# Layer 2: u half a step sooner on VectorE, and the queue's spreads and store of B and C at other steps

**Profile.** How to read it: one execution, slowest core, us unless ns; L and a number is a source line. 1 busy time by engine, 2 the same in 40 slices (tenths; PEclk the granted TensorE clock), 3 DMA queues, 4 the chain that set the end, 5 groups by cost and what they waited for, 6 DMA issues and landing times.

```text
span 3185.4 us, 40495 instructions
## 1 busy us (share of the span) xinstructions
PE 2970.0 (93%) x12544; PEld 1711.4 (54%) x12544; DVE 2802.9 (88%) x2272; ACT 2457.5 (77%) x2784; POOL 1125.7 (35%) x872
## 2 busy tenths in 40 slices
PE   4999999999999999999999999999999999999865
PEld 4655555555555555555655555545555555555422
DVE  7999999999999999993039999999999999999987
ACT  5899999999999999996457666666666676666642
POOL 2421221222222122123014444444445444444554
PEclk7999999999999999999999999999999999999977
DMA  7588777887877877785577776677677777777621
GB/s 225 155 252 247 240 236 237 256 248 237 255 236 245 249 235 241 230 261 174 183 251 271 264 272 255 254 288 259 245 267 279 261 273 265 264 263 259 218 104 72
DMA packets 315101, 758.30 MB, mean 238 GB/s; under 512 B 14825, under 2 KB 49138, under 8 KB 283250
## 3 DMA queue, kind: packets, MB, share of 16 engines
q1 hardware_dynamic: 314994, 757.20, 71.4%
HBM read 684.79 MB, written 72.35 MB: 238 GB/s over the span
## 4 chain that ended last, share of the span: by engine, by line
issue 36%; ACT 26%; POOL 14%; PE 11%; DVE 9%; DMA 2%; SPq 1%; ACTq 0%; POOLq 0%; DVEq 0%
POOL y L925 12%; ACT edge L389 9%; ACT edge L383 8%; ACT edge L370 4%; PE ps_layer L1277 4%; ACT edge L377 3%; DVE hs L1206 3%; DMA adj_slot<-in_adj_dram 2%; PE ps_layer L600 2%; PE ps_layer L1258 2%; PE ps_layer L588 1%; DVE edge L483 1%; POOL y L972 1%; DVE adj_slot L453 1%; DVE stage L463 1%
## 5 line engine op out<-in xcount | busy, mean ns | idle before, releaser
L600 PE MATMUL ps_layer<-edge,msg 128*128 128x512 f32 x2048 | 920.2, 592 | 1.4 <-DVE msg L446 1.4
L925 POOL TENSOR_TENSOR y<-y,hc 128x1024 f32<-128x1024 f32 x224 | 527.7, 2356 | 725.3 <-DVE hc L1215 725.2
L1277 PE MATMUL ps_layer<-whole,h 128*128 128x512 f32 x1568 | 741.0, 603 | 0.1
L1105 ACT ACTIVATE whole<-ps_layer 128x512 f32<-128x512 f32 x784 | 424.1, 593 | 328.3 <-PE ps_layer L1258 320.4
L483 DVE SCALAR_TENSOR_TENSOR edge<-edge 128x2048 f32<-128x2048 f32 x256 | 599.3, 2341 | 75.2 <-ACT edge L389 73.7
L1206 DVE TENSOR_TENSOR_SCAN hs<-da,state,ps_layer 128x512 f32<-128x512 f32 x512 | 626.0, 1264 | 18.7 <-POOL state L926 8.0
L588 PEld LDWEIGHTS ps_layer<-ident,adj_slot 128*128 128x128 f32 x4096 | 462.3, 143 | 242.7 <-ACT edge L383 131.1
L588 PE MATMUL ps_layer<-ident,adj_slot 128*128 128x128 f32 x4096 | 520.4, 280 | 74.8 <-DVE adj_slot L453 45.7
L600 PEld LDWEIGHTS ps_layer<-edge,msg 128*128 128x128 f32 x2048 | 369.7, 190 | 372.2 <-issue 370.4
L370 ACT ACTIVATE edge<-edge 128x2048 f32<-128x2048 f32 x256 | 493.4, 1927 | 3.0 <-DVE edge L483 3.0
L389 ACT ACTIVATE edge<-edge 128x2048 f32<-128x2048 f32 x256 | 491.0, 1918 | 2.0
(11 more groups left out here) (111 smaller groups left out, 2196.6 us busy)
## 6 DMA issues: line engine op xcount, KB each, us to landing
adj_slot<-in_adj_dram SPq DMA_DIRECT2D x452, 1024.0 KB, 7.8
bc_sb<-bc_rows SPq DMA_DIRECT2D x128, 1024.0 KB, 6.5
rows_turned<-stage SPq DMA_DIRECT2D x60, 1024.0 KB, 9.0
adj_slot<-rows_turned SPq DMA_DIRECT2D x60, 1024.0 KB, 4.8
x_both<-in_x_dram SPq DMA_DIRECT2D x16, 256.0 KB, 8.2
out_dram<-x_both SPq DMA_DIRECT2D x16, 256.0 KB, 2.5
og<-out_dram SPq DMA_DIRECT2D x16, 256.0 KB, 7.2
out_dram<-og SPq DMA_DIRECT2D x16, 256.0 KB, 11.8
```

Of the source, the lines that this page charges most:

```text
L600: ins = nc.tensor.matmul(acc, msg[:, j, :], edge[:, k % EDGES, b * GR:(b + 1) * GR], start=(j == 0), stop=(j == N // P - 1))
L925: nc.gpsimd.tensor_tensor(v, v, hc[:, k % 2], ALU.add).then_inc(y_added, 1)
L1105: nc.scalar.activation(whole[:, k % 2, b, :], bank(b % 2), ACT.Identity).then_inc(kept, 1)
L1277: ins = nc.tensor.matmul(acc, h2[:, j, :], rows, start=first, stop=last)
```

**Old kernel.**

- time, median of 3 runs: 3183.7 us (3183.33 to 3187.16)
- the profiled execution: 3187.2 us, span 3185.4 us
- PE busy: 2970.0 us (93%)
- DVE busy: 2802.9 us (88%)
- ACT busy: 2457.5 us (77%)
- POOL busy: 1125.7 us (35%)
- mean granted TensorE clock: 0.971

**Reference program.**

```python
h = maximum(layernorm(x), 0)
x = x + weights(adj) @ (h @ W + B)            # layer 1
h = maximum(layernorm(x), 0)
# layer 2
h = relu(adj @ h @ gcn_w + gcn_b)
h = layernorm(h) * ln_g + ln_b
xc, z = split(h @ w_in)                       # 256 channels each
u = silu(causal_conv4(xc) + conv_b)
dbc = u @ w_xp                                # rank 8 for dt, 16 for B, 16 for C
dt = softplus(dbc[:, :8] @ w_dt + b_dt)
state = exp(dt * A) * state + dt * B * u      # 16 states for each channel, row by row
y = sum over states of state * C  +  u * D_skip
x = x + (y * silu(z)) @ w_out
```

**Patch.** On VectorE, u = conv * sig moves from step 9's second place (behind the feed of item 10) to step 9's first place, which is walked at the end of step 8, behind the feed of item 9 and ahead of item 8's weigh. On SyncE, the spreads of quads 1, 2 and 3 move from steps 3, 6 and 10 to steps 4, 7 and 11; the store of B and C moves from step 13 to step 15; the wait for this store and the spread of quad 0 move from step 14 to step 0 of the next group.

```diff
--- before.py
+++ after.py
@@ -887,15 +887,15 @@
                 if isinstance(g, int) and (g, k) == (0, K // 2):
                     for kept_all in (done["raw_kept0"], done["raw_kept1"]):
                         sp.wait_ge(kept_all, 16 * ((G - 1) * RAWS // 2 + 1))
-                if k in (3, 6, 10) and items_in(g):
-                    spread(g, par, {3: 1, 6: 2, 10: 3}[k])
-                if k == 13 and prep_in(g):
+                if k == 0 and items_in(g):
+                    sp.wait_ge(bc_stored, 16 * (g - 1))
+                    sp.sem_inc(bc_settled, 1)
+                    spread(g, par, 0)
+                if k in (4, 7, 11) and items_in(g):
+                    spread(g, par, {4: 1, 7: 2, 11: 3}[k])
+                if k == 15 and prep_in(g):
                     sp.wait_ge(xp_read, g)
                     sp.dma_start(bc_rows[1 - par], xp[0:BC, :]).then_inc(bc_stored, 16)
-                if k == 14 and prep_in(g):
-                    sp.wait_ge(bc_stored, 16 * g)
-                    sp.sem_inc(bc_settled, 1)
-                    spread(g + 1, 1 - par, 0)
                 if k == ROWS_AT and final_in(g):
                     sp.wait_ge(og_ready, g - 2)
                     sp.dma_start(out_v[g - 3], og[:, :, :]).then_inc(og_kept, 16)
@@ -1158,7 +1158,7 @@
                         dve.wait_ge(conv_done, H * (g - 1) + h + 1)
                         dve.sem_inc(v_own, 1)
             o += CONV
-            if (k, last) == (9, True):
+            if (k, last) == (9, False):
                 dve.wait_ge(sig_u, g)
                 after(dve, dtu_ready, g - 1)
                 after(dve, y_start, H * (g - 1))
```

**Forecast.** VectorE was taken to set the pace, busy some 90 of 95 us. Saving 2.1 us in 15 groups, 31 us, less 1 us for new small waits, gave 3153 us, between 3143 and 3172.

**Effect.** Faster: a run takes 0.75% less time than it did.

The kernel after takes 3161.6 us (median, 3157.4 to 3164.2), against 3185.4 us for the kernel before (3183.3 to 3187.4): the ratio is 0.9925, with a 95% interval of 0.9913 to 0.9937, or 24 us less.

A forecast was written before the change was run, and what follows sets the result against it.

The forecast's parts named there:

- The place of u: VectorE, layer 2: behind the earlier feed, u can start at 1998.1 us instead of 2002.76 without a stall.
- a margin of 1.4 us: VectorE at u's earlier place: sig_u ready at 1996.69 us, feed ended at 1998.09, so u would not stall.
- The 2.1 us a group at sz: VectorE's wait at sz for ScalarE's sigmoid of z, 16.9 us in 8 groups, claimed to be saved.
- everything behind it comes 3.5 us sooner: Layer 2, behind u: with u earlier, later work comes 3.5 us sooner and sz's longest wait, 3.2 us, goes.
- TensorE's standstill of 3.5 us: TensorE standing until u is there: 3.52 us in the group shown, 26.8 us in 8 groups.
- then loses nothing: TensorE at u: with u at its earlier place, its standing of 3.52 us in the group shown goes.
- 1 us for new small waits: Deduction of 1 us from the summed saving of 31 us, for small waits that might newly appear.
- The queue's moves cost nothing: SyncE's moved spreads and stores should cost nothing: quad 0's spread at 2019.08 us, first reader at 2041.72.

**Why the prediction was right, and which term was off.**

**The place of u is the cause, as forecast.** The forecast put u behind the earlier feed without a stall, and let everything behind it come sooner. With u's place alone moved, the kernel took 3160.7 us against 3186.9 us (0.9925), the same ratio as the whole change (3161.6 against 3185.4 us, 0.9925). The forecast gave u a margin of 1.4 us, and that was read rightly: in a group of the kernel after, u's sigmoid was ready at 2275.56 us and the feed ended at 2276.96, and u's waits rose by only 2.3 us in six groups.

**The 2.1 us a group at sz were the right size.** sz is VectorE's product of z with ScalarE's sigmoid of z, and the forecast priced the change by its wait for that sigmoid. The waits of sz fell by 28.6 us in 14 groups, 2.04 us each. But "the wait of sz" is a place and no cause. With that wait taken away and u left where it was (a gate of z * u, which needs no sigmoid), the kernel took 3183.7 us against 3183.8: VectorE then waited 25.4 us in the same 14 groups for the softplus that ScalarE makes a few steps later. What had to come sooner was the whole chain from u: TensorE's product with w_xp, ScalarE's B, C and rank rows, the sigmoid of z, dt. The forecast had this half right, in that it moved u and said that everything behind it comes 3.5 us sooner.

**The chain came even further ahead.** The forecast took TensorE's standstill of 3.5 us. TensorE's clock fell in it as well, so that the product ran at half speed; both are gone (the rows are in the last section). That TensorE "then loses nothing" holds at u alone: it stood 49.0 us for u before and not at all after, but its waits for ScalarE's evictions rose from 4.1 to 50.7 us, and ScalarE's for VectorE's dt from 21.9 to 49.8. VectorE sets the pace, so the time that the others gained became waiting elsewhere.

**The term that was off: 1 us for new small waits.** The forecast's sum was 2.1 us in 15 groups, 31 us, less 1 us for new small waits. The 31 came to 28.6 us, since the first group's wait stays and 14 groups are left. The 1 us came to 13.5 us: at the layer norm's stats 8.0 and its Newton steps 3.2, at u 2.3. Against them 7.5 us were won at the scan, which makes 6.0 net, and so 22.6 us by the two profiles and 24 by the medians instead of 30. The 7.5 us were luck: no step of the forecast has them, and without them the same rows give 15.1 us, about 3170 us, near the far end of the range (3172).

The cause of most of the 13.5 us is the turn of the loop, the branch with which each engine goes back to the loop's start once in two groups. After the change TensorE is no longer held at u, and is further ahead of VectorE at the end of a group; its progress releases two loads of 1 MB, and these are in flight when ScalarE, which has to wait for VectorE's dt, takes the branch. ScalarE then stands 4.6 to 5.3 us instead of 1.4 to 1.6. TensorE waits for it (6.88 us in one turn), and the next group's norm comes late. VectorE's own turn comes later, when the loads are through, and became shorter: 1.1 to 1.3 us instead of 2.6 to 2.7, 7.4 us in five turns, which is nearly all that was won at the scan.

The DMA engines between 2312 and 2316 us of after show what ScalarE waits behind, and between 2312 and 2319 us what ends it. Queue, kind, packets, MB, share of 16 engines:

```profile
q1 hardware_dynamic: 396, 1.38, 94.8%
```

```profile
q1 hardware_dynamic: 642, 1.85, 71.8%
q14 instruction: 3, 0.02, 1.0%
```

The first of these three packets, between 2316.6 and 2316.8 us:

```profile
q14 instruction: 1, 0.01, 9.7%
```

ScalarE's last row before its branch ends at 2313.80 us. No instruction packet moves while the loads fill 94.8% of the engines; the first one moves at 2316.7 us, 2.9 us behind that row, and ScalarE goes on at 2318.45 (the other two move behind that, at 2318.5 and 2318.9). In before, where the loads had hardly begun, a packet moved at 2134.6 us, 0.3 us ahead of the end of ScalarE's last row, and ScalarE went on at 2136.52. The profile does not say which engine a packet is for, but the distance points to it: in all 35 turns of the seven kernels traced for this document, a packet moves 1.7 to 2.1 us before ScalarE goes on, and one 2.1 to 2.4 us before VectorE's first scan. What differs is how late that packet comes. The Trainium skill, page "Runtime: NRT & Kernel Launch", section "Instruction fetch mechanics", says that "A taken branch whose target isn't in the current 2-page window forces a DMA fetch of the target page before execution can continue". The trace agrees: ScalarE goes on 1.75 us behind the packet here and 1.9 us behind it in the turn of before.

That it is these loads was shown by holding them back. Held until ScalarE had passed its turn, ScalarE's gap fell from 24.1 us in all to 7.3, but VectorE's gap before its first scan rose to 20.4 us in five turns (5.8 after) and the time stayed at 3163.4 us. Held until VectorE had passed too, both gaps were short (1.4 and 1.3 us at most), 8.5 of the 13.5 us given back were there again, and the kernel took 3150.7 us, 33 us below the kernel before. The other 5.0 us (stats 2.8, Newton steps 1.1, u 1.1) have no cause shown. Holding the loads back was not tried with u at its old place, so how much it would give there is open.

**The queue's moves cost nothing, with u moved.** That was forecast, with 22 us between the spread of quad 0 and its first reader; after, it goes out at 2299.40 and is read at 2317.21, 17.8 us later. The kernel takes 3161.6 us with the moves and 3160.7 without them, ratio 0.9925 in both cases. They did take TensorE's waits for loads away (32.5 us without them, none with them), but TensorE does not set the pace. With the old place of u the moves alone made the kernel slower by 0.27% (3194.5 against 3186.9 us), which the forecast did not have. Why is only partly seen: VectorE's gaps at the turns are 17.0 us instead of 13.2, and this profile accounts for 2.7 us of span.

**To carry to other kernels.**

A wait's row names the place where an engine notices that a chain is late; before removing that wait, follow the chain back to the instruction that starts it, and move this one. An idle row of the pacing engine says what can be won at that row, not what comes back elsewhere (28.6 us and 13.5 us here): ask what the engines that now run ahead will release sooner, and what that meets. Where a program has a loop, look at its turns for "issue" gaps, or first rows behind the branch with an implausible releaser, see when the instruction packets move, and try to keep large loads out of the few us around the branch of an engine that the pace hangs on.

**What the runs showed of the hardware that was not expected.**

**TensorE's granted clock was halved after a standstill of 3.5 us.** Windows of the kernel before around the product of u, and then the same of after (stretch, us, PE busy, PEld, DVE, ACT, POOL, granted clock, DMA share, GB/s):

```profile
2000.00:2002.00 2.00, 0.51 (x2) 0.00 (x0) 1.97 (x3) 0.59 (x1) 1.78 (x2) 1.00 0.84 258
2002.00:2004.00 2.00, 0.00 (x0) 0.00 (x0) 2.00 (x3) 0.00 (x0) 0.00 (x0) 0.65 0.91 309
2004.00:2006.00 2.00, 1.97 (x3) 0.58 (x4) 2.00 (x2) 1.06 (x1) 0.81 (x1) 0.50 1.02 353
```

```profile
2279.00:2281.00 2.00, 2.00 (x5) 0.39 (x4) 2.00 (x3) 1.40 (x2) 1.70 (x1) 1.00 0.99 342
```

In this group of before TensorE stood for 3.5 us until u came, and the granted clock fell to 0.50, which is 1.2 GHz, just for the product that the chain waits for; over all groups its matmuls took 1057 ns in the median, and 592 ns after, at 2.4 GHz. So the wait for u cost the chain not 3.5 us but about 5 (3.52 us of standing and 3.63 - 1.91 = 1.7 us in the product). After, the clock falls at the loop's turn instead, to 0.50 from 2318 to 2322 us, behind the hole of 6.88 us.

**ScalarE's or VectorE's gap at the loop's turn is between 1.1 and 5.3 us in these kernels, by what the DMA engines carry.** For VectorE's turn: 1.1 us with the DMA share at 0.01 to 0.02 (after, 2318 to 2322 us), 2.7 with it at 0.89 to 0.97 (before, 2138 to 2142 us), and 3.9 with it at 0.95 to 0.98 (with the loads held until ScalarE's turn alone). The profile names another engine as the releaser of most of these gaps (GpSimd's state, ScalarE's decay), but what the scan needs of these had long been done: in before the scan is put down to the copy of state at 2143.16 us, and after, the same scan starts at 2320.65 us, ahead of that copy at 2322.03.
